# Embedding gathers in groups of four, with a wait for each group's landing

### What is the reference?

```python
e = jnp.stack([tbl_0[ids[:, 0]], ..., tbl_39[ids[:, 39]]], axis=1)      # (2048, 40, 32)
iidx, jidx = jnp.triu_indices(40, k=1)
z = jnp.einsum('bpd,pde,bpe->bp', e[:, iidx, :], bilinear_matrices, e[:, jidx, :])
h = jnp.concatenate([z, dense_ctx], axis=1)                              # (2048, 796)
h = jnp.maximum(h @ W_top1 + b_top1, 0.0)                                # 512
h = jnp.maximum(h @ W_top2 + b_top2, 0.0)                                # 256
y = h @ W_top3                                                           # (2048, 1)
```

### Which lines change?

Within a turn GpSimd waits, ahead of every fourth gather after the first, until all earlier gathers of that turn have landed. Ahead of each turn but the first it waits until the turn before has landed in full. A turn of 512 rows has 16 gathers (four groups), one of 256 rows has 8; a block's last turn has a single field, with 4 or 2.

```diff
+BURST = 4
...
             for n, (o, c) in enumerate(TURNS):
                 if n >= R_SLOTS:
                     pool.wait_ge(turned, n - R_SLOTS + 1)
-                for f in GATHERED[c]:
+                landed = turned_with(n % R_SLOTS, n) - ROWS[o] // P * len(GATHERED[c])
+                if n:
+                    pool.wait_ge(gathered[(n - 1) % R_SLOTS], 16 * turned_with((n - 1) % R_SLOTS, n - 1))
+                for i, f in enumerate(GATHERED[c]):
                     field = CF * CHUNK_OF_STEP[c] + f
                     for t in range(ROWS[o] // P):
+                        if (i * (ROWS[o] // P) + t) % BURST == 0 and i + t:
+                            pool.wait_ge(gathered[n % R_SLOTS], 16 * (landed + i * (ROWS[o] // P) + t))
                         nc.gpsimd.indirect_dma_start(
                             out=rows[:, n % R_SLOTS, t, f, :], out_offset=None, in_=tables[field][:, :],
                             in_offset=bass.IndirectOffsetOnAxis(
```

### Where does the old version spend its time?

The page is one execution under the profiler, slowest core; times in us unless marked ns, Lnnn a source line. Parts: engine busy times, 40 slices in busy tenths (PEclk is TensorE's granted clock), DMA queues, the critical chain, the costliest instruction groups (busy, mean ns, idle before and its releaser), DMA issues.

```text
span 784.7 us, 18185 instructions
## 1 busy us (share of the span) xinstructions
PE 701.1 (89%) x7942; PEld 272.7 (35%) x7942; DVE 563.9 (72%) x584; ACT 76.3 (10%) x136; POOL 512.3 (65%) x535
## 2 busy tenths in 40 slices
PE   2477678957899999999999999999999999998988
PEld 1343444422232332322233233322233234444445
DVE  3666777635779889667688888677788797557660
ACT  2100010100000110010000100000001000110111
POOL 6777777777777777777777777777777777300000
PEclk8699999989999999999999999999999999999999
DMA  4974212100000101100001101100001001000000
GB/s 83 135 99 109 38 29 40 17 14 14 15 14 15 33 15 35 21 15 14 15 15 24 24 14 27 16 15 15 14 14 24 14 14 15 9 2 2 2 2 2
DMA packets 61369, 20.30 MB, mean 26 GB/s; under 512 B 46348, under 2 KB 60485, under 8 KB 61291
## 3 DMA queue, kind: packets, MB, share of 16 engines
q0 software_dynamic: 16896, 8.68, 7.5%
q1 hardware_dynamic: 44395, 10.46, 7.2%
HBM read 19.07 MB, written 0.04 MB: 24 GB/s over the span
## 4 chain that ended last, share of the span: by engine, by line
PE 44%; POOL 36%; issue 13%; DVE 5%; DMA 1%; ACT 0%; DVEq 0%
POOL rows L348 36%; PE U L564 15%; PE bank_z L581 12%; PE misc L611 11%; DVE prod L485 5%; PE misc L519 2%; PE U L542 2%; PE U L611 2%; DVE ones L469 1%; DMA idx<-in_ids 0%; DMA rows<-in_tbl,idx 0%; PE bank_z L589 0%; ACT h L402 0%; ACT y L406 0%; DVEq L478 0%
## 5 line engine op out<-in xcount | busy, mean ns | idle before, releaser
L485 DVE TENSOR_TENSOR prod<-U,x_T 128x1024 f32<-128x1024 f32 (+1 forms) x458 | 499.8, 1134 | 170.2 <-PE U L564 169.9
L348 POOL DMA_INDIRECT rows<-in_tbl,idx x528 | 511.5, 969 | 163.6 <-issue 160.6
L564 PE MATMUL U<-x_T,W 32*128 32x512 f32 (+1 forms) x2116 | 258.1, 550 | 46.2 <-DVE prod L485 40.7
L581 PE MATMUL bank_z<-prod,select 128*32 128x512 f32 (+1 forms) x2100 | 237.5, 521 | 0.0
L564 PEld LDWEIGHTS U<-x_T,W 32*128 32x128 f32 x2116 | 96.3, 186 | 166.6 <-DVE prod L485 105.8
L611 PE MATMUL misc<-z,W 128*32 128x512 f32 (+1 forms) x952 | 124.8, 530 | 0.0
L581 PEld LDWEIGHTS bank_z<-prod,select 128*32 128x32 f32 x2100 | 48.0, 108 | 156.1 <-DVE prod L485 85.5
L519 PE MATMUL misc<-ones,tabs 125*32 125x512 bf16 (+1 forms) x1050 | 72.8, 354 | 11.3 <-DVE ones L469 11.3
L469 DVE TENSOR_SCALAR ones<-idx_wide,row_of 125x2048 bf16<-125x2048 f16 (+3 forms) x100 | 59.4, 615 | 18.0 <-PE misc L519 14.5
L542 PE MATMUL U<-ident,rows 128*32 128x128 f32 x1056 | 46.1, 283 | 19.0 <-DMA rows<-in_tbl,idx 18.9
L519 PEld LDWEIGHTS misc<-ones,tabs 125*32 125x32 bf16 x1050 | 37.3, 102 | 54.7 <-issue 38.6
(11 more groups left out here) (35 smaller groups left out, 60.2 us busy)
## 6 DMA issues: line engine op xcount, KB each, us to landing
rows<-in_tbl,idx POOLq DMA_INDIRECT x528, 2.4
idx_wide<-idx_rows SPq DMA_DIRECT2D x3, 500.0 KB
idx_wide<-idx_rows SPq DMA_DIRECT2D x3, 375.0 KB
prod<-in_tbl SPq DMA_DIRECT2D x4, 156.2 KB
W<-in_W_top SPq DMA_DIRECT2D x1, 512.0 KB
idx_wide<-idx_rows SPq DMA_DIRECT2D x2, 250.0 KB
prod<-in_tbl SPq DMA_DIRECT2D x3, 125.0 KB
idx_wide<-idx_rows SPq DMA_DIRECT2D x2, 187.5 KB
```

Source lines behind the costliest of these rows:

```text
L348: nc.gpsimd.indirect_dma_start(out=rows[:, n % R_SLOTS, t, f, :], out_offset=None, in_=tables[field][:, :], in_offset=bass.IndirectOffsetO ...
L485: last = nc.vector.tensor_tensor(prod[:, (2 * g + h) % P_SLOTS, 0:R, m * N:(m + n) * N].rearrange("p r (m n) -> p r m n", m=n), U[:, at:at ...
L564: last = nc.tensor.matmul(U[:, at + r % 2, m * N:(m + 1) * N], W[r * DIM:(r + 1) * DIM, at_W:at_W + P], x_T[r * DIM:(r + 1) * DIM, x_slot( ...
L581: last = nc.tensor.matmul(bank_z[r * DIM:(r + 1) * DIM, 0:N], sel, prod[:, (2 * g + r // 2) % P_SLOTS, r % 2, m * N:(m + 1) * N], start=(k ...
```

### What were the times without the change?

| | us |
|---|---|
| median of three runs | 788.52 (786.57 to 788.71) |
| the profiled execution: its time | 786.52 |
| the profiled execution: its span | 784.7 |
| PE busy (matmul) | 701.1 (89%) |
| DVE busy | 563.9 (72%) |
| POOL busy | 512.3 (65%) |
| chain that ended last: PE / POOL / issue / DVE | 44% / 36% / 13% / 5% |

### What did the forecast say?

GpSimd's gathers were taken to bind the first half outright and keep a small lead in the second. 788.5 us plus 158 us (115 x 1.43 - 6) gave 946 us, range 915 to 980 us in 8 cases of 10.

### Did it help?

Run time went up by 23.8%.

The changed kernel takes 974.73 us (median of 10 runs, 971.12 to 978.08), the kernel before in the same session 787.51 us: a ratio of 1.238, 95% interval 1.236 to 1.240, or 187 us more. The profiled execution took 972.72 us, its span is 970.7 us, 186.0 us above the span before.

The account below looks back on a forecast made before the run.

Parts of the forecast that it names:

- A group lasts 1.43 us longer: GpSimd's groups of four gathers: waiting for the landing makes each last 6.43 us in place of 5.0.
- All waits cost the same: 115 x 1.43: The 115 waits before the landing that starts TensorE's last backlog: each costs 1.43 us; less 6 us hidden, 158 us reach the end.
- Two waits at one place cost as one: Waits ahead of GpSimd's gathers: one price of 1.43 us each, with no extra counted where two stand together.
- TensorE's backlog hides only about 6 us: End of the last 512-row block: some 58 us of TensorE cycles remain after the landing, hiding about 6 us of delay.
- The end follows the gathers of the last 512-row block, not the last gather: End of the kernel: set by that block's gathers, ending near 592 us before the change; 66 short-block gathers come behind them.
- The short block and the last layers follow unchanged: After the last 512-row block: the remaining 128 us stay as they were.
- The strongest way to no loss, a shorter gather in an emptied queue: Rival, GpSimd's gathers: 0.94 us falls by a third, returning 1.43 us per group, 788 us; within 0.3% given 0.02.

### Why was the prediction right, and where it was short?

946 us was forecast, 915 to 980 us, slower; 974.7 us was measured, inside the range but near its upper edge. The mechanism was right, and the sum was 29 us short: one price was taken for all waits, and two kinds of wait cost more. Below, a turn is the filling of one buffer by GpSimd, and the 458th of the 528 gathers is the one whose landing TensorE last waited for in the changed kernel, near the end of the last block of 512 rows.

The main cause: GpSimd stops ahead of each group of four gathers until the last of the four before has landed, 2.3 us after its start, where it used to start the next gather after 1.25 us. With the same number of waits at the same places, but asking for landings long past, the kernel took 787.27 us, as before the change (787 us). In the changed kernel the pauses ahead of the 458th gather add up to 197.8 us more than before, and that gather starts 194.6 us later. TensorE then waits 161.0 us for gathers in place of 18.9 us.

- *A group lasts 1.43 us longer (3 x 1.25 + 2.4 + 0.28 in place of 5.0).* Right for the ordinary group, in part by luck. The pause is 1.62 us (median) in place of 0.30 us, so a group lasts 1.32 us longer, and the parts are in the chain: 2.3 us from start to landing, 0.26 us to the next start. Of the 114 waits ahead of the 458th gather, the 74 that stand after 140 us and alone cost 1.44 us each in the mean (pause 1.74 us); seven of them, with pauses of 2.2 to 3.3 us, make up the difference to 1.32.
- *All waits cost the same: 115 x 1.43.* This is the step that was mis-sized. Early landings are slow: the 17 waits in the first 140 us pause 3.00 us on average, 45.9 us in all over the usual 0.30 us, where 24 us were counted. The forecast took the median landing of the whole run, 2.4 us. In the kernel before the landings of this stretch already took 2.9 us (median), and nothing on GpSimd waited for them. Without the first block's 16 waits the kernel took 936.6 us, 38 us less, where one price for all would have given 27 us.
- *Two waits at one place cost as one (implied in the one price).* They cost more: 23 of those 114 waits stand at turns that also wait for a free buffer, and these pause 2.30 us on average, 46.0 us in all where 33 us were counted. Most of the excess is a start 0.74 us behind the landing in place of 0.26 us. With the two waits in the other order the kernel took 964.7 us, about 10 us less.
- These three sums are 106.4 + 45.9 + 46.0 = 198 us; the gathers themselves took 3.2 us less, and the 458th gather started 194.6 us later (780.79 against 586.17 us).
- *TensorE's backlog hides only about 6 us.* It hid 8.6 us: from the start of the 458th gather to the end it was 198.5 us before and 189.9 us after. 194.6 - 8.6 is the 186.0 us by which the span grew.
- *The end follows the gathers of the last 512-row block, not the last gather.* Right. Without the waits among the last block's gathers the last gather started 22.4 us earlier, and the kernel took 978.6 us, no less than with them.
- *The short block and the last layers follow unchanged.* Right: 128.2 us before and after.
- *The strongest way to no loss, a shorter gather in an emptied queue.* Did not occur: the median gather took 945 ns before and after. The sum of this rival does not come out either: a third of 0.94 us is 0.31 us, and four of them are 1.25 us, not 1.43 us.

That TensorE runs at a lower mean clock (0.882 in place of 0.976 of full speed) and is busy 48.6 us longer is a consequence, and it is paid while TensorE would wait anyway. The stretches of the kernel before and of the changed one (us; busy time and instructions of PE, of PEld, which is its weight loads, of DVE, ACT and POOL; granted clock; share and rate of DMA):

```profile
140.00:400.00 260.00, 238.26 (x2418) 78.34 (x2418) 194.16 (x183) 21.77 (x38) 197.37 (x206) 0.98 0.11 18
```

```profile
140.00:400.00 260.00, 188.62 (x1902) 68.78 (x1906) 150.06 (x149) 15.47 (x29) 148.61 (x155) 0.84 0.08 14
...
800.00:970.00 170.00, 159.07 (x2114) 74.79 (x2106) 105.47 (x114) 19.27 (x40) 56.96 (x60) 1.00 0.04 8
```

From 140 to 400 us TensorE gets about a fifth less work done (1902 matmuls in place of 2418) while it waits for gathers, and the mean clock there is 0.84; in the last 170 us, with its backlog to work off, it is at 1.00, the higher of its two levels (2.4 GHz). A slower TensorE did not hold the gathers up: GpSimd waits for it only where a buffer must be free, and that buffer was filled twelve turns earlier and is long empty (the one that GpSimd turns to at 411.24 us, since about 147 us). From the start of the 458th gather to the end it was 189.9 us with all waits, 190.4 us without the last block's, 190.5 us without the first block's, and 190.2 us with the two waits swapped, at mean clocks from 0.882 to 0.903.

The Trainium skill's page "DMA: Bandwidth & Descriptors", section "Anatomy of one DMA — SWDGE (gpsimd) path", gives about 2.0 us as fixed cost for a DMA that GpSimd issues, most of it until the arrival is confirmed. The median landing here, 2.3 us for 16 KB, lies near it; the early ones, up to 7.9 us, do not. Before the change gathers started every 1.25 us although each took 2.4 us to land, so the landing cost GpSimd nothing; a wait behind every fourth gather lays it bare.

### What carries over to other kernels?

In this kernel a wait for landing behind a group of DMAs cost, for each group, the time from the last start to its landing plus the step to the next start, less one start-to-start interval; 2.3 + 0.26 - 1.25 = 1.3 us. Read the landing in the stretch where the wait falls, not as a median of the run, since a transfer that was slow but unobserved becomes a cost when somebody waits for it. Then multiply only by the waits that lie ahead of the last hand-over that the consumer could not cover; here the 17 in the last block cost nothing. Where two waits stand ahead of one gather, the order in which they are written can count: with the one that ends last written first, the kernel was about 10 us faster.

### What did the runs show of the hardware?

- Landings of the same gather took 2.2 to 7.9 us. The slowest lie where weights and tables load (80 GB/s up to 16 us and 123 GB/s from there to 50 us after the change): the chain shows 3.33 us at 8.36, 7.88 at 16.91, 4.13 at 29.00 and 4.06 at 38.13 us. Between 140 us and the 458th gather the two longest pauses, 5.41 and 3.29 us, stand behind a load of `idx_wide` (187 to 500 KB) by SyncE: one was issued at 344.05 us, and the gather at 343.75 us, which started 0.3 us earlier, landed 5.73 us after its start. That the loads are the cause is not shown, for no run took them away; and six other pauses of 2.2 to 3.0 us, at single waits, lie where only 8 to 12 GB/s were moved.
- A gather that waits for a landing alone starts 0.26 us after it. With a second wait, for a buffer long free, written ahead of the one for the landing, the latter becomes an instruction of GpSimd's sequencer, and the gather starts 0.74 us after it. In the other order it starts 0.26 us after the landing. In the order of the change two waits cost nothing when both are met (pause 0.30 us).
